# Channel attention on Trainium2: the weighted row sum split between GpSimd and VectorE

**Trace summary.** One profiled execution on the slowest core, in us unless ns is written; L12 is line 12 of the kernel. 1 busy time (PEld: TensorE's weight loads), 2 busy tenths in 40 slices (PEclk: granted clock), 3 DMA queues, 4 the chain that ended last, 5 costly groups with the idle time before them and its releaser, 6 DMA issues. The chain is left out here.

```text
span 11214.2 us, 118046 instructions
## 1 busy us (share of the span) xinstructions
PE 9028.3 (81%) x33048; PEld 5123.8 (46%) x33048; DVE 8118.7 (72%) x8629; ACT 5089.7 (45%) x9595; POOL 6138.4 (55%) x3720
## 2 busy tenths in 40 slices
PE   6888878888778888788887899898979786777777
PEld 3333333333333333333333899746454543443434
DVE  7999979999889999699997211162727273876967
ACT  4555536555455555355553010254545441333344
POOL 5999949999769999499996000101010001442523
PEclk9999989999989999899998999898989897667677
DMA  3333323333233333133333000364545544000000
GB/s 112 112 101 113 118 77 105 118 111 101 90 118 101 108 120 107 75 120 114 101 110 111 0 0 0 123 187 136 160 156 146 174 122 138 3 12 15 0 15 6
DMA packets 315744, 1046.49 MB, mean 93 GB/s; under 512 B 36709, under 2 KB 52397, under 8 KB 309942
## 3 DMA queue, kind: packets, MB, share of 16 engines
q1 hardware_dynamic: 315290, 1041.42, 29.9%
HBM read 835.63 MB, written 205.65 MB: 93 GB/s over the span
## 5 line engine op out<-in xcount | busy, mean ns | idle before, releaser
L835 POOL TENSOR_TENSOR sc_g<-sc_h,sc_cs 128x784 f32<-128x784 f32 x2048 | 3749.0, 1853 | 250.0 <-DVE sc_h L796 127.6
L624 PE MATMUL sc_ps_y<-sc_g,ident 128*128 128x392 f32 x8192 | 3113.3, 517 | 106.5 <-DVE y L769 98.6
L796 DVE TENSOR_TENSOR_SCAN sc_h<-sc_a,sc_state,sc_slot 128x784 f32<-128x784 f32 x1216 | 2245.8, 1847 | 52.0 <-ACT sc_a L700 8.8
L624 PEld LDWEIGHTS sc_ps_y<-sc_g,ident 128*128 128x128 f32 x8192 | 1539.9, 199 | 1240.1 <-issue 261.9
L828 POOL TENSOR_TENSOR sc_dbu<-sc_du,sc_bs 128x784 f32<-128x784 f32 x832 | 1542.6, 1854 | 99.1 <-DVE sc_du L759 99.1
L796 DVE TENSOR_TENSOR_SCAN sc_h<-sc_slot,sc_state,sc_dbu 128x784 f32<-128x784 f32 x832 | 1523.9, 1832 | 49.2 <-POOL sc_dbu L828 31.5
L615 PE MATMUL sc_slot<-sc_stk,w_sel 96*128 96x512 bf16 (+1 forms) x2432 | 617.1, 335 | 968.1 <-DVE sc_h L796 967.9
L700 ACT ACTIVATE sc_slot<-sc_delta,w_A 128x784 f32<-128x784 f32 x832 | 763.3, 917 | 1388.9 <-DVE sc_h L796 1387.4
L777 DVE TENSOR_TENSOR sc_slot<-sc_du,sc_slot 128x784 f32<-128x784 f32 x1216 | 1169.3, 962 | 150.6 <-PE sc_slot L615 149.6
L700 ACT ACTIVATE sc_a<-sc_delta,w_A 128x784 f32<-128x784 f32 x1216 | 1132.9, 937 | 12.1 <-DVE sc_h L796 9.8
L615 PEld LDWEIGHTS sc_slot<-sc_stk,w_sel 96*128 96x128 bf16 x2432 | 168.1, 97 | 1646.0 <-DVE sc_h L796 1441.4
(11 more groups left out here) (305 smaller groups left out, 13401.7 us busy)
## 6 DMA issues: line engine op xcount, KB each, us to landing
sc_cs<-scan_rows SPq DMA_DIRECT2D x1024, 392.0 KB, 3.8
sc_bs<-scan_rows SPq DMA_DIRECT2D x448, 392.0 KB, 4.8
similarities<-ra_grown SPq DMA_DIRECT2D x112, 784.0 KB, 4.7
rb_prob<-similarities SPq DMA_DIRECT2D x112, 784.0 KB, 5.4
similarities<-ra_grown SPq DMA_DIRECT2D x112, 588.0 KB, 5.0
rb_prob<-similarities SPq DMA_DIRECT2D x112, 588.0 KB, 5.0
ex_up<-in_w SPq DMA_DIRECT2D x16, 1024.0 KB, 9.6
ex_down<-in_w SPq DMA_DIRECT2D x16, 1024.0 KB, 7.5
```

The costliest lines, as they stand in the source:

```text
L624: m = pe.matmul(ps_y[:, j, 0:HCH], w["ident"][:, :], g[:, i % GR, j * HCH:(j + 1) * HCH], start=(n == 0), stop=(n == NST - 1))
L796: dve.tensor_tensor_scan(h[:, i % HR, order], decays[:, order], inputs[:, order], state[:, k, s:s + 1], ALU.mult, ALU.add).then_inc(h_read ...
L835: pool.tensor_tensor(g[:, i % GR, :], h[:, i % HR, :], cs[:, n, :], ALU.mult).then_inc(g_ready, 1)
```

**Timings so far.**

- median of 3 runs: 11208.55 us (11203.28 to 11214.08)
- the profiled execution: 11215.84 us, its span 11214.2 us
- VectorE busy: 8118.7 us, 72% of the span
- GpSimd busy: 6138.4 us, 55% of the span
- TensorE busy: 9028.3 us, 81% of the span
- first and last `bound` of the attention stage: start 9470.6 and 11050.3 us

**Computes.**

```python
def _L3_attn_ref(x, w_qkv, b_qkv, w_proj, b_proj):
    DIM = 128; NUM_HEADS = 8
    B, L, C = x.shape                      # L = 3136 here
    H = NUM_HEADS; hd = C // H             # hd = 16
    scale = C ** (-0.5)
    qkv = x @ w_qkv + b_qkv
    q, k, v = jnp.split(qkv, 3, axis=-1)   # each to (B, H, L, hd)
    ...
    attn = (q * scale)[..., :, None] * k[..., None, :]
    attn = jax.nn.softmax(attn, axis=-1)
    out = jnp.einsum('bhlij,bhlj->bhli', attn, v)
    out = out.transpose(0, 2, 1, 3).reshape(B, L, C)
    return out @ w_proj + b_proj
```

**Modification.** The one VectorE reduce over `terms` is cut into two. The first sums the 128 rows of 16 of the denominators, and the reciprocal follows it. For the weighted half, GpSimd adds columns 8 to 15 to columns 0 to 7 of each row, in place, in an instruction of its own right behind its multiply; VectorE then sums the eight columns. The division on GpSimd waits for that second reduce too.

```diff
-        reduced, inverted, normed = sem("reduced"), sem("inverted"), sem("normed")
+        halved = sem("halved")
+        summed, reduced, inverted, normed = sem("summed"), sem("reduced"), sem("inverted"), sem("normed")
 ...
 # VectorE, body j
                     k, rk = j - 2, (r + 2) % EVERY
                     if live(k):
-                        wait(dve, weighted, k + 1)
                         wait(dve, normed, k - 1)
-                        dve.tensor_reduce(sums[:, rk % 2, :, :], terms[:, rk, :, :, :], AX_X, ALU.add).then_inc(reduced, 1)
-                        wait(dve, reduced, k + 1)
+                        wait(dve, grown, 2 * k + 2)
+                        dve.tensor_reduce(sums[:, rk % 2, 0, :], terms[:, rk, 0, :, :], AX_X, ALU.add).then_inc(summed, 1)
+                        wait(dve, summed, k + 1)
                         dve.reciprocal(inv[:, rk % 2, :], sums[:, rk % 2, 0, :]).then_inc(inverted, 1)
+                        wait(dve, halved, k + 1)
+                        dve.tensor_reduce(sums[:, rk % 2, 1, :], terms[:, rk, 1, :, 0:HD // 2], AX_X, ALU.add).then_inc(reduced, 1)
 ...
 # GpSimd, body j, k = j - 1, behind the multiply that signals weighted
+                        wait(pool, weighted, k + 1)
+                        pool.tensor_tensor(terms[:, rk, 1, :, 0:HD // 2], terms[:, rk, 1, :, 0:HD // 2],
+                                           terms[:, rk, 1, :, HD // 2:HD], ALU.add).then_inc(halved, 1)
                     k, rk = j - 2, (r + 2) % EVERY
                     if live(k):
                         wait(pool, inverted, k + 1)
+                        wait(pool, reduced, k + 1)
                         wait(pool, flipped, k - 1)
                         pool.tensor_tensor(head_out[:, rk % 2, :], sums[:, rk % 2, 1, :], inv[:, rk % 2, :], ALU.mult).then_inc(normed, 1)
```

**Estimate beforehand.** VectorE bounded attention before, at 8.64 us a tile; afterwards a closed chain through GpSimd's order would, at 9.15. That adds 0.5 us for each of 112 tiles, 57 us, plus some 2 us fill and drain: 11267 us, 11240 to 11295.

**Outcome.** The edit cost 0.55% of the run time.

| | before | after |
|---|---|---|
| median (5 runs each) | 11210.26 us (11203.28 to 11226.95) | 11275.21 us (11254.3 to 11288.64) |
| span of the profiled execution | 11214.2 us | 11266.9 us |
| VectorE busy | 8118.7 us | 8020.1 us |
| GpSimd busy | 6138.4 us | 6388.8 us |

The ratio is 1.0055, with a 95% interval of 1.004 to 1.007: the changed kernel is slower by about 62 us (45 to 78 us). VectorE does 99 us less work and GpSimd 250 us more.

The account below looks back on a forecast made before the run.

Parts of the forecast that it names:

- VectorE set the pace: Attention stage before the change: VectorE has nearly no idle time, and successive bounds start 8.64 us apart.
- What VectorE saves: VectorE's reduces in attention: 4.41 us becomes about 2.25 and 1.2, so 7.6 us a tile instead of 8.64.
- What GpSimd gets: GpSimd in attention: one more add with 1024 outputs, 2.35 us, and 0.1 us for the wait on its own multiply.
- a closed chain through GpSimd's instruction order: Attention stage after the change: GpSimd's order through bound, with the new add, sets the pace at 9.15 us a tile.
- The growth of the distance: Between successive bounds in attention: 9.15 against 8.64 us, 0.5 us more for each of 112 tiles, 57 us.
- the step from multiply to add: On GpSimd in attention: multiply 4.55 us, and 0.1 us for the add's wait on it.
- Low until bound: In attention, from GpSimd's low to the start of VectorE's bound: 0.45 us.
- Filling and draining the four stages: At the edges of the four attention stages: some 2 us added in all.
- the ring: Division, low, bound, shift, multiply, closed over the next tile: 6.67 us before, 9.1 to 9.2 with add and wait.

**Why the prediction was right.**

**What bounded the stage before.** In each tile GpSimd makes a lower bound, low; VectorE makes bound from it; ScalarE rounds that; GpSimd makes shift from both, multiplies by v, and divides for an earlier tile. The prediction said that VectorE set the pace of the attention stage: 8.64 us from one bound to the next, with no idle time. That holds: with the reduce only cut in two and nothing moved, VectorE was still the pace, at 8.73 us a tile.

**What VectorE saves.** The prediction took two reduces of about 2.25 and 1.2 us for the one of 4.41 us; they take 2.28 and 1.16 us. From start to next start they take 2.31 and 1.08 us, 1.05 us less than the 4.44 of the one. The prediction left out that the instruction behind the second reduce holds the next one back 0.08 us longer, so VectorE needs about 7.7 us a tile (8.64 less 1.05 plus 0.08), not 7.6. Neither number shows in the time, as VectorE then idled 1.27 us before each bound.

**What GpSimd gets.** The prediction fitted GpSimd's instructions at 0.17 us and 2.1 ns an element and expected 2.35 us for the add; its own fit gives 2.32 us, and the add takes 2.32 us. The Trainium skill, page "GPSIMD Engine Reference", section "3.1 Elementwise — side-by-side cycle accounting", gives about 2.6 cycles an element for this kind of instruction and works with a clock of 1.2 GHz. That page's figures make, as an estimate, 2.2 us for 1024 elements before a fixed part. The 2.32 us of the trace agree with it.

**Why the time grew: the main cause.** The prediction said that a closed chain through GpSimd's instruction order, with the new add on it, would become longer than VectorE's work. It does, and this is the main cause. From start to start in the trace after: division 0.41, low until bound starts 0.49, bound until shift starts 0.84, shift 0.41, multiply 4.59, add 2.29, together 9.03 us, which is the measured distance between two bounds. Before, the distance was 8.64 us. Three numbers show that the add's place on this chain is what counts. With the add cut to 512 outputs (1.07 us shorter) the distance fell by 1.06 us and the program took 11155.87 us. With VectorE's second reduce kept at 16 columns (1.07 us more work a tile) the distance stayed at 9.03 us and the program took 11282.53 us against 11275.21 us, inside each other's intervals. With the same add moved between low and shift, where GpSimd had idled 0.93 us for VectorE and ScalarE, the distance fell to 7.96 us and the program took 11162.95 us, a ratio of 0.9958 (0.9945 to 0.997) to the kernel before, where the change has 1.0055 (1.004 to 1.007).

**What it was not.** Cutting the reduce in two gave 1.002 (1.0011 to 1.0028), less than half of the loss and not on top of it, since in the changed kernel VectorE idles. The two engines also don't slow each other by more overlap: GpSimd's multiply took 4.52 us before and 4.51 after, and in the kernel before the 112 reduces took 4.407 to 4.410 us, the last of a stage included, beside which GpSimd had next to nothing to do:

```profile
9710.46 4.41 DVE L1540 TENSOR_REDUCE ca_sums<-ca_terms 112x256 f32<-112x4096 f32 x1
9710.47 0.46 POOL L1575 TENSOR_TENSOR ca_head_out<-ca_sums,ca_inv 112x128 f32<-112x128 f32 x1 [0.54 <-DVE ca_inv L1542]
...
9715.93 0.46 POOL L1575 TENSOR_TENSOR ca_head_out<-ca_sums,ca_inv 112x128 f32<-112x128 f32 x1 [5.01 <-DVE ca_inv L1542]
```

The Trainium skill, page "SBUF — State Buffer", section "Who interferes with whom", says that a VectorE reduce never contends with GpSimd on trn2; these equal times, with and without GpSimd at work, agree.

**Where the sizes were off.** Two terms of the sum missed, in opposite directions, and neither had a row behind every part of it. The growth of the distance was put at 0.5 us a tile, or 57 us; it was 0.39 us (9.025 against 8.638 us over 12 and 13 tiles of steady work). The terms added to 9.12 us and were rounded up to 9.15, the add was put at 2.35 where its step is 2.29, and the step from multiply to add at 4.65 us (4.55 and 0.1 for the wait) where it is 4.59. Low until bound was put at 0.45 us, which the kernel before could not show, as bound came 1.33 us after low there; it is 0.49. Over the 27 distances of each of four images 0.39 us make 42 us. Filling and draining the four stages was put at 2 us, with no reason given, and takes 8 us: from the first instruction of a stage to the start of its last projection the four sums are 1027.4 us before and 1077.0 after, 49.6 us more, of which 42 are the steady distance. Nearly all of the 8 us lie at the third bound of each stage. VectorE has nothing to reduce up to there, so GpSimd's order sets the distance in both kernels and the whole add counts: in the second image it grew from 6.13 to 8.53 us, and over the four images these distances grew by 9.2 us, 7.6 more than four steady tiles give. So the prediction put 59 us on the stages, where 50 were measured. Its time, 11267 us, is yet 8 us short of the measured 11275.21 us, as the medians differ by 15 us more than the stages account for. That the time came out so close is luck in part; the mechanism is not.

**What stays open.** The medians differ by 65 us (62 by the ratio, 45 to 78 by its interval) and the attention stages account for 50, which lies inside the interval. In the profiled pair 3 us of 52.7 lie elsewhere. The pauses between two attention stages scatter from 189 to 205 us in the kernel before alone, so single profiles don't tell whether the remaining 12 to 15 us are noise or another effect of the change. The four variants' stage sums, taken the same way, differ from 1027.4 us by +12.6 (reduce cut in two only), +51.2 (sixteen columns summed), -71.7 (shorter add) and -64.1 us (add in the gap), and their medians from the kernel before by +20, +72, -55 and -48 us: each 7 to 21 us higher. Within the profiled executions alone, the growth outside the stages is 11.9, 4.3, 0.9 and 16.6 us for the four, and 3.1 us for the change. Part of it is scatter that the change can't make: the code ahead of the first attention stage is the same in all six kernels, and that stage began at 9461.2 us before, at 9465.7 after, and between 9461.5 and 9469.1 us in the four variants. A small cost outside the stages is possible; no run isolated it.

**What to carry to other kernels.**

Before work is moved to an engine that looks idle, split its idle time into the part that waits for the bottleneck (here 1.1 us at the division and about 0.8 of 1.77 us at shift; it fills up) and the part that is the latency of a round trip it starts itself (0.93 us; it stays). Sum start-to-start times once around the ring in the engine's own order: if that exceeds the bottleneck's new work, the change loses whatever it saves there. The same instruction put behind the one that starts the round trip hides the latency; here that order turned a loss of 0.55% into a gain of 0.4%.

**What the runs showed of the hardware that was not expected.**

- Two VectorE reduces of 2048 columns cost no more than one of 4096 from their start to the next instruction's start (2.30 and 2.14 against 4.44 us); the split cost 0.09 us a tile in all, which shows up behind them. Their listed durations (2.28 and 2.23 us) overlap with the next instruction.
- The small scalar_tensor_tensor on VectorE was listed at 0.24 us behind the reciprocal and at 0.32 us behind a reduce, in each kernel where the reduce stands in front of it, with 0.08 us more until the next start. Why wasn't tested.
- Short GpSimd instructions were listed a little shorter with the add in the gap: shift at 0.44 to 0.45 and low at 0.39 us, against 0.46 and 0.40 us before. Why wasn't tested.
- A GpSimd instruction behind the multiply started 4.59 us after it where it waited for the multiply's own semaphore (the add of the change), and 4.49 us after it where it didn't (the division, with the add in the gap). No run changed the wait alone.
